# A join between two stages: batch 0 normalised after eight more pairs of gathers, three additions moved behind a series of vector operations

## The diff under test

Three things move; no instruction is added or removed.

1. The three additions that are last in the tuple, those of batches 5, 6 and 7, go from behind steps 14, 15 and 20 to behind step 30; that of batch 4 stays behind step 13, those of batches 2 and 3 behind steps 4 and 6.
2. POOL's normalising of batch 0 moves from ahead of the gathers of batch 3 (part 1's second batch) to ahead of those of batch 5 (part 2's first). At this place `gather` has already waited for the stores of all parts.
3. In the join, POOL's normalising of batch 1 moves from step 20 to step 31, which is behind the low half of the rates (step 28). In the rounds after the join it stays at step 20.

```diff
-LATE_ADDS = (4, 6, 13, 14, 15, 20)
+LATE_ADDS = (4, 6, 13, 30, 30, 30)
...
-            if f.state_space and p == 1 and b == part.batches[1]:
+            if f.state_space and p == 2 and b == part.batches[0]:
                 next(f.state_space.pool)
...
-            if ahead and ahead[1] and n == 20:
+            if ahead and ahead[1] and n == (20 if now else 31):
                 normalise(pool, nc, m, s, ahead, stage)
```

## What the kernel has to compute

```python
def _layernorm(x, axis=-1, eps=1e-05):
    m = jnp.mean(x, axis=axis, keepdims=True)
    v = jnp.var(x, axis=axis, keepdims=True)
    return (x - m) / jnp.sqrt(v + eps)

# sixth layer: every token goes to its two best of eight experts
    raw_gate = softmax(einsum('btd,de->bte', x, gate))
    topk_scores, topk_idx = jax.lax.top_k(raw_gate, 2)
    ...
    out = einsum('bte,betd->btd', gate_topk, expert_out)

# seventh layer: a state-space layer
    xz = einsum('bld,ed->ble', x, in_proj_w); xin, z = split(xz, 2)
    xin = silu(causal convolution of xin with conv_w, + conv_b)
    dt, Bmat, Cmat = split(einsum('bld,ed->ble', xin, x_proj_w), ...)
    delta = softplus(einsum('blr,dr->bld', dt, dt_proj_w) + dt_proj_b)
    hs = scan over l of  h = exp(delta * A) * h + delta * Bmat * xin
    y = (einsum('bldn,bln->bld', hs, Cmat) + xin * D) * silu(z)
    ... einsum('bld,od->blo', y, out_proj_w)

    x = x + _L1_ffn_ref(_layernorm(x), ...)      # sixth
    x = x + _L1_attn_b_ref(_layernorm(x), ...)   # seventh
```

## Where the time went without the edit

| | |
|---|---|
| median of 3 runs | 2196.28 us (2196.02 to 3198.2) |
| profiled execution | 2190.83 us, span 2188.8 us |
| mean granted TensorE clock | 0.843 of full speed |
| PE, PEld busy | 1633.5 us (75%), 968.6 us (44%) |
| DVE busy | 1663.4 us (76%) |
| ACT busy | 1059.2 us (48%) |
| POOL busy | 1094.1 us (50%) |
| POOL gathers L753, both top-2 stages | x128, 128.3 us busy |

### Its profile

The page is one execution under the profiler, slowest core; times in us unless marked ns, Lnnn a source line. Parts: engine busy times, 40 slices in busy tenths (PEclk is TensorE's granted clock), DMA queues, the critical chain, the costliest instruction groups (busy, mean ns, idle before and its releaser), DMA issues. The chain is left out here.

```text
span 2188.8 us, 28413 instructions
## 1 busy us (share of the span) xinstructions
PE 1633.5 (75%) x8355; PEld 968.6 (44%) x8402; DVE 1663.4 (76%) x3350; ACT 1059.2 (48%) x2010; POOL 1094.1 (50%) x875
## 2 busy tenths in 40 slices
PE   5636955899999996965556963897898898884692
PEld 2226941233333334963346941343444344343691
DVE  6985555888888864557885655999999989998564
ACT  4442650566666674637733641444444444431361
POOL 5635751222222013762227745666666666575776
PEclk8755976899999997987867986898898898896896
DMA  8703225333333301231013620000000000000363
GB/s 253 116 1 55 78 74 61 38 43 43 42 43 45 46 2 35 82 99 38 0 42 97 172 57 22 0 1 1 1 1 0 0 0 0 0 0 16 113 170 100
DMA packets 150618, 108.69 MB, mean 50 GB/s; under 512 B 16744, under 2 KB 141936, under 8 KB 150352
## 3 DMA queue, kind: packets, MB, share of 16 engines
q1 hardware_dynamic: 137296, 80.00, 18.5%
q0 software_dynamic: 13184, 27.06, 4.1%
HBM read 42.97 MB, written 44.38 MB: 40 GB/s over the span
## 5 line engine op out<-in xcount | busy, mean ns | idle before, releaser
L1831 POOL TENSOR_TENSOR m_hc<-m_state,bc 128x512 f32<-128x512 f32 x256 | 377.8, 1476 | 218.1 <-DVE m_state L1765 218.1
L1194 DVE TENSOR_REDUCE maxima<-banks 128x1 f32<-128x512 f32 x512 | 320.4, 681 | 48.0 <-remote 24.1
L1688 ACT ACTIVATE banks<-banks,rates 128x512 f32<-128x512 f32 x256 | 168.8, 661 | 338.3 <-PE banks L1526 337.7
L1150 ACT ACTIVATE h_p<-banks 128x512 f32<-128x512 f32 x512 | 274.7, 596 | 114.0 <-PE banks L1044 112.0
L1765 DVE TENSOR_TENSOR_SCAN m_state<-banks,m_drive 128x512 f32<-128x512 f32 x256 | 310.2, 1212 | 23.3 <-ACT banks L1688 20.9
L432 ACT ACTIVATE hid<-banks,slot 128x128 f32<-128x128 f32 x708 | 211.4, 367 | 142.2 <-PE banks L351 142.2
L351 PE MATMUL banks<-xt,slot 128*128 128x128 f32 x1416 | 218.2, 291 | 23.8 <-issue 19.9
L1036 PE MATMUL banks<-ks,qs 128*128 128x512 bf16 x470 | 190.4, 408 | 41.9 <-DMA qs<-nothing 23.1
L1517 PE MATMUL banks<-high,choose 128*128 128x512 f32 x256 | 148.0, 578 | 83.5 <-POOLq L52 43.0
L359 PE MATMUL banks<-slot,hid 128*128 128x128 f32 x1416 | 206.8, 282 | 0.0
L351 PEld LDWEIGHTS banks<-xt,slot 128*128 128x128 f32 x1416 | 191.1, 203 | 31.5 <-issue 27.7
(11 more groups left out here) (630 smaller groups left out, 3204.7 us busy)
## 6 DMA issues: line engine op xcount, KB each, us to landing
xg<-sorted_x SPq DMA_DIRECT2D x38, 256.0 KB
sorted_y<-ys SPq DMA_DIRECT2D x38, 256.0 KB
qs<-part SPq DMA_DIRECT2D x144, 64.0 KB
ks<-part SPq DMA_DIRECT2D x144, 64.0 KB
sorted_x<-zeros SPq DMA_DIRECT2D x3, 1984.0 KB, 15.6
xg<-rows SPq DMA_DIRECT2D x20, 258.0 KB
t1w<-in_t1w SPq DMA_DIRECT2D x16, 256.0 KB, 5.8
yg<-home SPq DMA_DIRECT2D x16, 256.0 KB
```

Of the source, the lines that this page charges most:

```text
L1150: act.activation(f.p[:, slot % 2, j, :], m.bank[5 + item % SHIFTED_BANKS][:, :], ACT.Exp, scale=1.0 / math.sqrt(HD)).then_inc(f.exps, 1)
L1194: dve.reduce_max(f.maxima[:, tile, head:head + 1], m.bank[bank][:, :], AX_X).then_inc(f.ring_read, 1)
L1688: act.activation(m.bank[2 + n % 2][:, :], m.bank[2 + n % 2][:, :], ACT.Exp, scale=f.rates[:, col:col + 1]).then_inc(f.decays, 1)
L1831: pool.tensor_tensor(f.hc[:, n % 8, :], f.state[:, n % 4, :], f.bc[:, now[1] % 2, 1, :], ALU.mult).then_inc(f.weighed, 1)
```

## Forecast, written ahead of the run

The prediction took an order of waits in the join, not engine capacity, as the bound: 26.3 us taken away, 8.3 put on, 18.0 us off 2196.28 gives 2178.3 us. Its own range was 2171.4 to 2180.1, widened to 2169 and 2188.

## Measured

Change in run time: -0.74%.

The changed kernel takes 2178.87 us (median of four runs, 2174.97 to 2182.69) against 2196.15 us: ratio 0.9926, 95% interval 0.9902 to 0.9950, so some 16 us faster. One of the four runs of the kernel before, at 3198.20 us, lies far outside the others; the median of 2196.15 includes it and the ratio leaves it out. Timed again beside the kernel before on another chip it gave 0.9934 (0.9919 to 0.9949). The forecast was 2178.3, 18.0 us faster.

What follows compares the result with a forecast made beforehand.

Steps and rivals of the forecast that it cites:

- The bound: Join ahead of the scan: late gathers and additions held the series 26.4 us past the logarithm; PE waited 43.0 us.
- Part 1: POOL normalises batch 0 16 gathers later, arriving just in time without delay; its gathering ends 20.0 us earlier.
- the starved gathers: Rival: weight copies on DVE hold up the 16 moved gathers; gain falls to 8.1 us, time 2188.2; chance 0.09.
- Part 2: DVE in the join: series starts at the logarithm, 1313.5; three additions follow the low half, 6.99 us uncovered.
- The 26.3 us that the series would gain: DVE's series in the join, started by the logarithm instead of late additions: 26.3 us taken away.
- DVE's drain: At DVE's entry into the barrier: may add up to 1 us, of which the forecast took nothing.
- The sum, 18.0: PE's start behind the barrier: 26.3 us taken away, 8.3 put on, 18.0 us earlier, reaching the kernel's end.
- Part 3: Batch 1 normalised behind POOL's low half, beside the three additions: lengthens them by 1.35 us, between 0 and 2.20.
- The rival on the other side: Lower clock lasts through the scan's first round: up to 30 us price, kernel 12 us slower, 2208.5; chance 0.04.

Runs made afterwards that it cites:

- the kernel with one addition behind: Changed kernel with only batch 7's addition behind the series and batch 1 normalised between gathers of batches 6 and 7: ratio 0.9892, on a second chip 0.9893.

## Looking back

### Why the prediction was right, step by step

**The bound.** Two chains were named, POOL's gathers and the softplus chain up to the logarithm. The first two experiments separate them: with the old gathers and the additions moved, the series runs early and the end waits for rows (PE starts at 63.6); with the new gathers and the additions in their old places, PE starts at 51.3.

**Part 1, POOL in time.** The forecast let POOL reach the normalising about 0.3 us ahead of the statistics, by a spacing of 1.40 us. It was 1.7 us ahead. The line of the gathers in 1252 to 1284 us, beside the copies, against the earlier trace rows:

```profile
L753 POOL DMA_INDIRECT yg<-sorted_y,front2index x24: 940/956/1258, 1252.2 to 1282.7; - x24
```

is a spacing of 30.5/23 = 1.33 us, where the sixteen undisturbed gathers of the earlier trace rows have 1.25. So the starved gathers, as that rival had them, did not come, but a small loss is there: 21 of these 24 ran beside a copy L610 (0.50 us each) and took 1.03 us on average, 1.26 at most, while every gather with no DVE instruction beside it took 0.94 or 0.95. The rule of the Trainium skill that stood beside that rival ("SBUF — State Buffer", section "Who interferes with whom") speaks of a vector copy that locks GpSimd out; these rows agree in kind, at 0.1 us a gather. The gathers behind the normalising have no L610 beside them and a spacing of 1.34 all the same (1289.20 to 1320.00), since some of them met other DVE work. The longest, with what ran beside it:

```profile
1308.76 1.22 DVE L1730 SCALAR_TENSOR_TENSOR m_z<-m_z_tanh,m_z_half 128x1024 f32<-128x1024 f32 x1 [2.59 <-ACT m_z_tanh L1644]
1308.85 1.95 POOL L753 DMA_INDIRECT yg<-sorted_y,front2index  x1 [0.30 <-issue]
```

The experts were not slowed: their last 19 transposes took 17.6 us before and 17.7 after (first to last start of L289).

**Part 2, what was removed and added.** The 26.3 us that the series would gain came out as 25.4, 25.3 and 26.6 in the three profiles against the first of before; the two lower ones are those with the longer convolution. Series to low half: 11.06 us for the 10.98 forecast. The additions: 8.19 us for 6.99 + 1.35 = 8.34. PE follows their end by 0.11 us where 0.26 was taken; the 1 us that the forecast's range held for DVE's drain is shown by no run. The sum, 18.0, against 17.35 in the first profile, 17.5 in the means and 16.3 (11.0 to 21.5) by the ratio of the timed runs. That the median came within 0.6 us of the forecast is in part luck: the second ratio gives 14.5 (11.2 to 17.8), below the forecast's own 16.2 to 19.4 though its interval reaches into them.

**Part 3, contention.** The price taken, 1.35 us, is 1.44 by the experiment that undoes it. Against the 6.99 us of three undisturbed additions it is 1.20. What the forecast did not say is that the old place, too, has a price once the gathers end earlier: the normalising then falls on the series.

**What the sum hid.** The forecast costed the three additions as uncovered and left it there, though it had noted that DVE is free from 1306.8 to 1313.5, 6.7 us. Two of the three additions (4.7 us) fit there, as the kernel with one addition behind shows. It read the change as two parts that both help; the second undoes part of what the first gives.

**The clock.** The rival on the other side did not come: the granted clock stood at 0.75 in the ten microseconds in which PE starts, against 0.68 before:

```profile
1339.00:1349.00 10.00, 8.09 (x24) 5.64 (x25) 6.26 (x11) 3.73 (x5) 2.26 (x2) 0.75 0.00 0
```

The first round of steps was not longer: from PE's first L1517 to the next L1752 it took 67.7 us, before 69.2. The shift, by the profiles, reaches the end within what executions differ by; whether a microsecond or two is given back (16.3 and 14.5 us by the two ratios of timed runs, against 17.5) stays open.

### What to carry to other kernels

Work that waits in the middle of an in-order queue delays all that stands behind it, whatever that waits for: look first for a wait with long, ready work behind it, and move the waiting work to where its input is just due. When the queue is mended, redo the sums for everything that was placed around the old bound: here additions that were better behind the series with late rows are better ahead of it with early ones, all but the last. And compare joins from a local event, since two profiled executions of one program can come to the same place several microseconds apart.

### What the runs showed of the hardware

- VectorE and GpSimd lose time to each other, on both sides: the low half L1755 took 1.25 us alone and 2.22 beside POOL's L1826; eight additions 2.3 us alone and 5.53 beside 4.6 us of POOL's wide operations; POOL's L177 and L181 took 1.03 and 1.17 us beside additions, 1.46 and 1.84 beside the series. Work moved off the path can still cost when it lands beside the path.
- An indirect gather is lengthened by VectorE's work too, not by copies alone: 0.94 or 0.95 us with no VectorE instruction beside it, 1.03 on average beside copies of 0.50 us, 1.95 beside L1730, which has two inputs of 128x1024 in on-chip memory and lasts 1.22 us.
- The same 16 matmuls (L1551) took 8.52 to 10.15 us over twelve profiles, the longer the later the granted clock rose from 0.50 to 1.00 within them.
- A barrier of four engines costs 0.1 to 0.3 us here (from the end of the last work ahead of it to PE's first matmul: 0.11 us in the changed kernel, 0.26 before), far less than what is unevenly placed ahead of it.
- The scan's rounds (from one L1752 to the next) came mostly as about 81 us or about 82.4 us, in an order that differs between executions of the same kernel: 81.0, 81.0, 80.7, 80.8, 82.6, 81.9 in one profile of before and 80.8, 82.4, 82.5, 80.9, 82.6, 81.9 in another. Three longer rounds in place of shorter ones make 4 us, as much as a small change is worth.
